# Attention and low-rank feed-forward layer on eight cores: value products all in bf16 parts, with half of the low parts of P subtracted by GpSimd, first splits and last tiles in another order

## What was changed

- Odd groups use the bf16 parts too: 12 matmuls, with a low part of P of their own. GpSimd makes it for the even groups, VectorE for the odd ones, into two buffers. All tiles of V are evicted as two bf16 parts.
- The first 20 pieces get a buffer each (in the room of the attention tiles) and are loaded at once, and their splits are placed along the first projection. One K/V slot fewer (5 for 6).
- The first feed-forward block (32 of the 128 steps) is woven into output tiles 12 to 15; its buffers move to `wsum` and `totl`. The normalisation of the rows moves from VectorE to ScalarE, with its factor from GpSimd.

```diff
-KV_SLOTS, Q_SLOTS, STG, OST = 6, 3, 3, 4
+KV_SLOTS, Q_SLOTS, STG, OST = 5, 3, 3, 4
+FM = 32
+EARLY = 20
...
-            self.put("p", a)
+            self.put("pa", a)
+            self.put("s", a)
...
                 if k == len(part) // 3:
-                    self.put("s", a)
+                    self.put("pb", b)
...
-            for a, b in ((0, ph), (1, ph), (0, pl)):
...
+        order = [(par, a, False) for par in range(2) for a in range(2)]
+        if w.wide(i):
+            order += [(0, 0, True), (1, 0, True)]
+        else:
+            order[2:2] = [(0, 0, True)]
+            order.append((1, 0, True))
...
+            p = (self.pl[i % 2] if low else self.ph[G % P_SLOTS])[:, par]
+            if low and not told:
+                e.wait_ge(s["v_pl" if w.wide(i) else "g_pl"], self.pl_no[G])
...
+    def low(self, e, G, name):          # by pool for "pa" (even), by dve for "pb" (odd)
-        if w.wide(i):
-            return
         if G >= 2:
             e.wait_ge(s["t_pv"], G - 1)
         if i < 4 * g:
             e.wait_ge(s["a_exp"], 2 * G + 2)
-            e.tensor_tensor(self.plf, self.p32f[b], self.phf[b], ALU.subtract).then_inc(s["v_pl"], 1)
+            e.tensor_tensor(self.plf[low], self.p32f[b], self.phf[b], ALU.subtract).then_inc(s[name], 1)
...
-        for n in range(STG):
+        for n in range(EARLY + STG):
             self.sp_stage(e, n)
...
-        self.flush()
-        end = []
+        steps = [self.ffn_step(m) for m in range(5, FM)]
+        end = [steps.pop(0) for k in range(4)]
         for ti in range(12, 16):
-            end += self.tile_out(ti)
+            for n, f in enumerate(self.tile_out(ti)):
...
+                end.append(f)
+                if n % 3 == 2 and (ti, n) <= (15, 8) and (ti, n) != (12, 20):
+                    end.append(steps.pop(0))
...
             elif kind == "ln2":           # now in act, before in dve
+                e.activation(out=x, in_=x, func=AF.Identity, bias=m[:, 4:5],
+                             scale=m[:, 3:4]).then_inc(s["a_x1"], 1)
```

More of the change, by code:

```diff
@@ L65, in wide @@
         return i % 2 == 1
-    def wide_tile(self, key):
-        return key[0] == "v" and self.wide(key[4] // 2)
     def put(self, *item):
@@ L75, in put @@
         self.items.append(item)
-        if item[0] in ("lo", "bmx", "bd2", "nc", "res", "tl") or item[0] == "ev" and self.wide_tile(item[1]):
+        if item[0] in ("lo", "bmx", "bd2", "nc", "res", "tl"):
             self.closed.add(self.bank[item[1:]])
@@ L89, in loads @@
             self.kv_next += 1
-            self.items.append(("kv", self.kv_next - 1))
+            if 2 <= self.kv_next - 1 < 5:
+                self.after(5 * (self.kv_next - 2), "kv", self.kv_next - 1)
+            else:
+                self.items.append(("kv", self.kv_next - 1))
         while self.q_next < min(self.q_free, 32):
@@ L119, in run @@
         self.put(*item)
-        if k == "ev" and self.wide_tile(item[1]):
-            self.after(1, "st", *item[1:])
-        elif k == "ev":
+        if k == "ev":
             self.after(1, "lo", *item[1:])
@@ L147, in run, with ffn_step, f @@
             self.after(1, "tl", *item[1:])
+        elif k == "fg":
+            self.after(1, "fl", item[1])
+        elif k == "fl":
+            self.after(2, "fu", item[1])
+    def ffn_step(self, m):
+        def f():
+            if m % 2 == 0 and self.ws:
+                self.do_split(self.ls_no[self.ws.pop(0)])
+            self.put("fh", m)
+            self.after(1, "fg", m)
+        return f
     def open(self, key):
@@ L220, in next_chunk @@
         for k in range(4):
-            self.after(2 + 3 * k, "ha", self.ls_no[("x", n, k)])
+            self.after((18 if x == 0 else 2) + 3 * k, "ha", self.ls_no[("x", n, k)])
     def weights(self, kind, lag):
@@ L273, in norm_rows @@
     def norm_rows(self, ti):
+        lag = 8 if ti < 12 else 3
         self.after(2, "ln", ti)
-        self.after(3, "ln2", ti)
-        self.after(4, "x1s", ti)
+        self.after(lag, "ln2", ti)
+        self.after(lag + 1, "x1s", ti)
         if ti not in (11, 15):
@@ L317, in merge @@
             assert (("bd", self.units[u][0], g),) in self.bank
+            for x in [x for x in self.later if x[1][0] == "kv" and x[1][1] <= self.slot0[u] + g]:
+                self.later.remove(x)
+                self.run(x[1])
             self.settle()
@@ L343, in merge @@
             self.value(gs[-1])
-        for f in end:
+        for n, f in enumerate(end):
+            if n in (2, 5, 8, 11):
+                self.do_split(self.ls_no[self.ws.pop(0)])
+            if ("n6", 31) in self.items and ("al", 12) not in self.items:
+                self.put("al", 12)
+            if n >= 13 and n % 3 == 1:
+                self.ffn_step(n // 3 - 4)()
+                self.step()
             f()
@@ L382, in build @@
         order += [("wo", i) for i in range(8)] + [("u1", i) for i in range(2)]
-        order += [("v1", 0), ("u2", 0), ("v1", 1), ("u2", 1), ("v2", 0), ("v2", 1)]
-        order += [(w, k) for k in range(2, 8) for w in ("v1", "u2")]
+        self.ws = [(w, k) for k in range(8) for w in ("v1", "u2")] + [("v2", 0), ("v2", 1)]
+        order += self.ws
         self.ls = [(t, None) for t in order]
@@ L391, in build @@
         self.after(1, "xs", 0)
-        rest = [t for t in order[5:20]]
+        at = [1, 6, 9, 13, 14, 15, 16, 17, 18, 21, 24, 26, 28, 29, 31]
         for n, f in enumerate(pro):
-            if rest and n >= 0:
-                self.do_split(self.ls_no[rest.pop(0)])
+            for k, m in enumerate(at):
+                if m == n:
+                    self.do_split(5 + k)
             f()
@@ L411, in build @@
                 self.merge(st, fill, head=14 if g == 0 else 8)
-        self.flush()
-        end = []
+        steps = [self.ffn_step(m) for m in range(5, FM)]
+        end = [steps.pop(0) for k in range(4)]
         for ti in range(12, 16):
-            end += self.tile_out(ti)
[L417 to L421, removed]
+            for n, f in enumerate(self.tile_out(ti)):
+                if ti == 15 and n == 11:
+                    end += [steps.pop(0) for k in range(4)]
+                if ti == 15 and n == 13:
+                    end += steps[:-2]
+                    del steps[:-2]
+                if ti == 15 and n in (17, 21):
+                    end.append(steps.pop(0))
+                end.append(f)
+                if n % 3 == 2 and (ti, n) <= (15, 8) and (ti, n) != (12, 20):
+                    end.append(steps.pop(0))
+        assert not steps
+        for f in end:
             f()
             self.step()
-        for t in ws:
+        for t in list(self.ws):
             self.do_split(self.ls_no[t])
@@ L488, in __init__ @@
         self.rowb = al("rowb", [128, 1024])
-        self.wsum = al("wsum", [128, 2, 2, 512])
+        self.wsumb = al("wsum", [128, 4096], BF16)
+        self.wsum = self.wsumb.bitcast(F32).rearrange("p (s h q) -> p s h q", s=2, h=2)
         self.totb = [al(f"tot{i}", [128, 2048], BF16) for i in range(2)]
@@ L518, in __init__ @@
         self.yt = [cut(A, 8 + 4 * i, 4).bitcast(F32) for i in range(2)]
-        self.h32 = [cut(A, 16 + 2 * i, 2).bitcast(F32) for i in range(4)]
-        self.hh = [cut(A, 16 + 2 * i, 2).rearrange("p (t two) -> p t two", two=2)[:, :, 1] for i in range(4)]
-        self.hl = [cut(A, 24 + i, 1) for i in range(4)]
+        hb = self.wsumb.rearrange("p (i t) -> p i t", i=4)
+        self.h32 = [hb[:, i].bitcast(F32) for i in range(4)]
+        self.hh = [hb[:, i].rearrange("p (t two) -> p t two", two=2)[:, :, 1] for i in range(4)]
+        self.hl = [self.totl[i // 2][:, i % 2] for i in range(4)]
         self.q2 = cut(A, 28, 4).rearrange("p (a h t) -> p a h t", a=2, h=2)
@@ L525, in __init__ @@
         self.v32 = [cut(Bb, 8 * i + 4, 4).bitcast(F32).rearrange("p (t d) -> p t d", t=8) for i in range(KV_SLOTS)]
-        self.qt = [cut(Bb, 48 + 2 * i, 2).rearrange("p (h t) -> p h t", h=2) for i in range(Q_SLOTS)]
-        self.p32 = [cut(Bb, 54 + 8 * i, 8).bitcast(F32).rearrange("p (s h q) -> p s h q", s=2, h=2)
+        self.qt = [cut(Bb, 40 + 2 * i, 2).rearrange("p (h t) -> p h t", h=2) for i in range(Q_SLOTS)]
+        self.p32 = [cut(Bb, 46 + 8 * i, 8).bitcast(F32).rearrange("p (s h q) -> p s h q", s=2, h=2)
                     for i in range(P_SLOTS)]
-        self.ph = [cut(Bb, 54 + 8 * i, 8).rearrange("p (s h q two) -> p s h q two", s=2, h=2, two=2)[:, :, :, :, 1]
+        self.ph = [cut(Bb, 46 + 8 * i, 8).rearrange("p (s h q two) -> p s h q two", s=2, h=2, two=2)[:, :, :, :, 1]
                    for i in range(P_SLOTS)]
[L531 to L534, removed]
+        self.p32f = [cut(Bb, 46 + 8 * i, 8).bitcast(F32) for i in range(P_SLOTS)]
+        self.phf = [cut(Bb, 46 + 8 * i, 8).rearrange("p (n two) -> p n two", two=2)[:, :, 1] for i in range(P_SLOTS)]
+        self.plf = [cut(Bb, 70 + 4 * i, 4) for i in range(2)]
```

(161 more changed lines are left out.)

25 lines of the change are left out of this document (10 added, 15 removed).

## What the kernel has to compute

```python
qkv = einsum('btc,oc->bto', x, qkv_w) + qkv_b
att = softmax(causal(q @ k.T / 8)); out = att @ v
x = layernorm(x + out @ out_w.T + out_b)
H = gelu((x @ U1) @ V1 + b1)
x = layernorm(x + (H @ U2) @ V2 + b2)
```

## The kernel as it stood

| what | value |
|---|---|
| the profiled execution | 2462.21 us, span 2460.7 us (core 2; the cores span 2435.0 to 2460.7) |
| PE, DVE, ACT, POOL busy | 2318.0, 1578.6, 1000.5, 121.6 us |
| chain of waits: PE, DMA, issue, DVE | 83%, 7%, 3%, 3% |
| sum of P, 128x2048 f32 (DVE, L1231) | x144, 330.5 us, mean 2295 ns |
| low part of P, 128x2048 (DVE, L1245) | x96, 219.6 us, mean 2287 ns |
| P x V in f32 (PE, L915) | x1280, 241.1 us |
| P x V in bf16 parts (PE, L922) | x1920, 218.7 us |
| 1800 to 1900 us: PE, DVE, POOL busy | 95.08, 91.28, 15.88 us |
| add on POOL, 128x1024 f32 (L1365) | x16, mean 2462 ns |

### Profiler output for the unedited kernel

How to read it: one execution, slowest core, us unless ns; L and a number is a source line. 1 busy time by engine, 2 the same in 40 slices (tenths; PEclk the granted TensorE clock), 3 DMA queues, 4 the chain that set the end, 5 groups by cost and what they waited for, 6 DMA issues and landing times.

```text
span 2460.7 us, 40190 instructions; the slowest of 8 cores (2435.0 to 2460.7 us)
## 1 busy us (share of the span) xinstructions
PE 2318.0 (94%) x14440; PEld 997.2 (41%) x14440; DVE 1578.6 (64%) x1557; ACT 1000.5 (41%) x1270; POOL 121.6 (5%) x108
## 2 busy tenths in 40 slices
PE   4799999999999999999999999999999888999997
PEld 1344444444443444444444444434343434444443
DVE  3325566869787888755577678788788652243343
ACT  3324444456455555433444445554444232222221
POOL 0000000000000000000000000011011112020210
PEclk9899999999999999999999999999999989999999
DMA  7765364355335231252631524153322261010111
GB/s 203 206 190 190 121 224 145 108 191 182 118 98 202 94 125 44 61 180 86 215 120 44 188 95 129 52 184 121 95 91 56 65 196 69 1 69 18 52 61 43
DMA packets 181985, 291.09 MB, mean 118 GB/s; under 512 B 42912, under 2 KB 121888, under 8 KB 178720
## 3 DMA queue, kind: packets, MB, share of 16 engines
q1 hardware_dynamic: 181792, 288.52, 36.6%
HBM read 196.21 MB, written 92.27 MB: 117 GB/s over the span
## 4 chain that ended last, share of the span: by engine, by line
PE 83%; DMA 7%; issue 3%; DVE 3%; ACT 2%; POOL 1%; SPq 1%; DVEq 0%; ACTq 0%; POOLq 0%
PE S L889 14%; PE F L771 9%; PE F L772 9%; PE F L773 9%; PE O L915 8%; PE O L922 7%; PE O L771 6%; PE O L772 5%; PE O L773 5%; PE S L771 3%; PE S L773 3%; PE S L772 3%; DMA stg<-x_fullT 2%; DMA stg<-qkv_wT 2%; DMA vs_scr<-arA 1%
## 5 line engine op out<-in xcount | busy, mean ns | idle before, releaser
L1113 ACT ACTIVATE arB<-S,mneg 128x1024 f32<-128x1024 f32 (+6 forms) x640 | 583.0, 964 | 539.0 <-PE S L889 294.8
L771 PE MATMUL F<-arA 128*128 128x512 bf16 x1064 | 411.8, 387 | 52.3 <-DVE arA L1140 21.5
L889 PE MATMUL S<-arB 64*128 64x512 bf16 (+7 forms) x3840 | 410.9, 343 | 26.3 <-ACT arB L1113 24.7
L772 PE MATMUL F<-arA 128*128 128x512 bf16 x1064 | 410.4, 386 | 0.0
L773 PE MATMUL F<-arA 128*128 128x512 bf16 x1064 | 409.7, 385 | 0.0
L1231 DVE TENSOR_TENSOR wsum<-wsum,arB 128x2048 f32<-128x2048 f32 x144 | 330.5, 2295 | 4.6 <-ACT arB L1113 0.3
L1245 DVE TENSOR_TENSOR arB<-arB 128x2048 bf16<-128x2048 f32 x96 | 219.6, 2287 | 108.1 <-ACT arB L1113 108.1
L889 PEld LDWEIGHTS S<-arB 64*128 64x128 bf16 x3840 | 149.4, 94 | 302.6 <-issue 201.7
L915 PE MATMUL O<-arB 128*64 128x512 f32 (+4 forms) x1280 | 241.1, 498 | 0.0
L922 PE MATMUL O<-arB 128*64 128x512 bf16 (+3 forms) x1920 | 218.7, 362 | 4.6 <-DVE arB L1250 2.7
L1307 DVE TENSOR_TENSOR arA<-arA 128x512 bf16<-128x512 f32 x128 | 93.3, 736 | 202.2 <-ACT arA L1036 197.5
(11 more groups left out here) (114 smaller groups left out, 2203.2 us busy)
## 6 DMA issues: line engine op xcount, KB each, us to landing
arB<-ks_scr SPq DMA_DIRECT2D x80, 512.0 KB, 4.4
arB<-vs_scr SPq DMA_DIRECT2D x80, 512.0 KB, 5.6
xs_scr<-arA SPq DMA_DIRECT2D x12, 2048.0 KB, 10.5
arA<-xs_scr SPq DMA_DIRECT2D x12, 2048.0 KB, 9.5
stg<-x_fullT SPq DMA_DIRECT2D x32, 512.0 KB, 6.0
ks_scr<-arA SPq DMA_DIRECT2D x64, 256.0 KB, 2.7
vs_scr<-arA SPq DMA_DIRECT2D x64, 256.0 KB, 3.3
stg<-qkv_wT SPq DMA_DIRECT2D x24, 512.0 KB, 4.9
```

Of the source, the lines that this page charges most:

```text
L771: e.matmul(out, lh, rh, start=start, stop=False)
L772: e.matmul(out, lh, rl, start=False, stop=False)
L889: last = e.matmul(self.S[par][:, h, q0:512], kt[hp, a], qt[hp, b, q0:512], start=(a + b == 0), stop=(a == 1 and d < 0))
L1113: e.activation(out=self.p32[G % P_SLOTS][:, par, :, q0:512], in_=self.S[par][:, :, q0:512], func=AF.Exp, bias=self.mneg[:, u:u + 1], scale ...
```

## On the chip

New time over old: 1.0574, so slower.

The changed kernel takes 2604.74 us (median of 4 runs, fastest 2600.12) against 2462.49; the ratio of comparable runs is 1.0574, 95% interval 1.0543 to 1.0604: 142 us slower. In some runs of every kernel here the cores of one die have a lower granted clock and take longer; ratios leave such runs out, and where each run had one such die, the other is read alone.

The account below looks back on a forecast made before the run. TensorE bounded the attention stages before; turns of GpSimd and VectorE were to replace it. 2462 - 28 - 25 - 20 + 186 = 2575 us, lowered to 2540 for diagonal groups; range 2405 to 2635.

Parts of the forecast that it names:

- GpSimd and VectorE take turns: Attention stages: VectorE operations on two SBUF inputs stand still during GpSimd's; a full pair has 11.2 us of turns, PE about 9.
- attention term: Attention stages: about 216 us lost to turns, perhaps 30 spared, so 186 added; about 20 of bf16's 53 us kept.
- 30 spared: Attention stages: perhaps 30 of the 216 us are not lost, where VectorE reads PSUM while GpSimd works.
- PE's saving kept: Attention stages: only about 20 of the 53 us from bf16 products remain, since PE no longer bounds these stages.
- GpSimd's low part: Attention stages: a low part of 2048 columns takes GpSimd about 4.6 us, twice its add of 1024 columns.
- the last one: Attention stages: diagonal groups may hide more of the loss, so the summed 2575 us was lowered to 2540.
- the sum's 2575 us: Whole kernel: 2462 less 28 (start), 25 (last tiles) and 20 (bf16 products), plus 186 for turns.
- Start and end: Start: loading first pieces at once returns about 28 of 47 idle us; last tiles: feed-forward steps fill about 25 us.
- The saving of the bf16 products: Value product: an odd group made of bf16 parts saves 0.47 us, about 53 us over 96 full and 64 diagonal groups.

## Review

### Why the prediction came out as it did

The forecast was 2540 us, slower by over 2%; 2604.74 was measured.

**The main cause, as forecast: GpSimd and VectorE take turns.** Its premise was that VectorE stands still on an operation with two SBUF inputs while GpSimd works, and that a full pair of groups (two groups of 256 keys that are not on the diagonal) then has more turns than PE has work. Shown: with GpSimd's subtraction in place the same 144 sums of P take 3481 ns instead of 2295, and it is those that meet work of GpSimd that are longer (4.14 us in the mean for 2.28, all cores). With the subtraction cut to 128 of 2048 columns and every wait kept, the kernel falls from 2604.74 to 2406.99 us (one run). With TensorE not waiting for GpSimd's results at all, the slowest core of the die whose clock was not lowered still takes 2583 to 2590 us. So it is the length of GpSimd's operation that costs, and in the first seven of the eight attention stages, which lose 127 us, it costs through VectorE: TensorE and the Exp on ScalarE wait there for GpSimd for 0.3 us at the most, on any core.

**The size of the attention term came out near in sum, by errors that offset each other.** It said 18 us more for each of the 8 units (pairs of heads) with g = 3, 9 for g = 2 and none below, 216 in all, less 30 spared and 20 of PE's saving kept: 166. The trace has 103.1 us for g = 3, 71.6 for g = 2 and 5.6 for the rest: 180. GpSimd's low part was put at 4.6 us, twice its f32 add of 1024 columns; it takes 3.60 us (whether the subtraction, the bf16 operand or the bf16 output makes it shorter, no run shows). Against that stand two things that the sum left out. One is the clock: PE stops for want of work, and the stretches at 1.2 GHz grow, so PE's busy time at that level went from 49 to 139 us (median of the cores, from the clock and matmul records). At 2.4 GHz the 90 us would be 45, an estimate of the most that the clock added. The other is that GpSimd is late itself in the last attention stage. It works in order, and a low part stood there behind an add that waited 16.1 us for a transfer; PE waited 44 to 49 us for GpSimd in that stage, which lost 53.3 us. That the sum came near in spite of both is luck.

**The step that failed was the last one**, from the sum's 2575 us down to 2540 "as diagonal groups may hide more". No row stood behind it, and the attention stages together lost more than the 166 us, not less: the stages with g = 1, where two pairs of four are diagonal, lost 9.7 us where none was forecast. The start and the last tiles, below, make the other part of the distance from 2575 us to the measured time.

**Start and end were too high.** Forecast: 28 and 25 us back; measured 19.3 and 14.0. At the start the idle of PE before the first attention stage has these two large pieces in the changed kernel, core 2:

```profile
PE F L808 <- DVE arA L1205: 16.2, 1, 16.2
PE F L808 <- DVE arA L1298: 15.8, 1, 15.8
```

The first is the first piece on its way. The second is new in kind; the chain of waits of that stretch leads to it:

```profile
43.57 0.68 SPq L769
44.81 0.93 SPq L691
45.84 0.69 SPq L699
46.63 15.73 DMA qs_scr<-arA
63.03 0.69 ACT arA L1158
64.23 0.76 DVE arA L1298
65.24 0.59 PE F L808
```

SPq is SyncE's queue, and L769 are the loads of the first pieces. 23 loads at once keep it busy from 2.92 to 44.8 us, the store of the first projected tile is issued only at 46.63 and lands 15.7 us later, and until then its buffer can't be evicted into. The gaps in the loads were filled, and one was opened behind the stores. Around the last tiles (last Exp to 33rd Gelu) PE's idle time fell from 27.6 of 216 us to 16.3 of 201, and the clock rose from 0.94 to 0.98 (the kernel before, then the changed one):

```profile
1928.00:2144.00 216.00, 188.44 (x884) 86.43 (x878) 91.54 (x122) 55.10 (x76) 28.81 (x24) 0.94 0.31 94
```

```profile
2083.00:2284.00 201.00, 184.71 (x874) 85.67 (x891) 84.15 (x118) 62.12 (x85) 37.29 (x33) 0.98 0.33 101
```

The forecast had taken nearly the whole gap for fillable. What is left is mostly the second feed-forward block waiting for VectorE's subtraction (12.1 us of PE's waits there).

**The saving of the bf16 products was too high too.** 0.47 us for each odd group was read from starts within a pair of one bf16 and one f32 group; a pair all in bf16 takes 2.79 us where that one took 3.17, so 0.38. Even with GpSimd's operation cut to a sixteenth, the kernel is only 11 us faster than the changed kernel with the odd groups back in f32 (one run of 2406.99 against a median of 2418.0 us). With all low parts made by VectorE, none by GpSimd, they cost more than they bring: 2498.32 us. So no division of the low parts that was run here pays for itself; what the change gained was its start and its end, 2418.0 us with the value product left as it was, 0.981 of the time before.

What stays open: how much of the 180 us is standing still and how much is the clock that follows from it was worked out from records, not run by itself. And of the 53.3 us of the last attention stage, how much is VectorE standing still and how much is GpSimd being late.

### What to carry to other kernels

Before work goes from VectorE to GpSimd, add both engines' operations on two SBUF tensors up as one queue, for each stage by itself: GpSimd's 3.60 us beside three operations of 2.2 us come to 10.2 us, with about 1 us of VectorE's other work on top, in a period that PE would have run in about 9 us. An idle engine is no spare capacity if it holds what the busy one needs; a look at how long a VectorE operation takes while GpSimd works (1.62 us for 0.69) tells it from a single row. Look also at what the idle engine already has in its own order of work: a result that others wait for can stand behind an operation that waits for a transfer, as in the last stage here. And an f32 matmul that spares a second engine a subtraction can be the cheaper one, even when its own engine is the bound (2418.0 us with it, 2498.32 with bf16 parts and all low parts on VectorE).

### What the runs showed of the hardware

- GpSimd's subtraction of 2048 columns with a bf16 second operand and a bf16 output took 3.60 us at the least of its 96 times, where two f32 adds of 1024 columns take 4.7. "GPSIMD Engine Reference" of the Trainium skill, section "Elementwise — side-by-side cycle accounting", has 4497 ns for an f32 add of 2048; the f32 rows here agree within 5%, the subtraction in mixed types is a fifth shorter.
- The standing still goes both ways and can cover the whole operation: GpSimd's subtraction of 3.60 us went up to 5.74 us behind a VectorE operation, VectorE's of 2.22 us up to 5.71 behind GpSimd. Evictions with one PSUM and one SBUF input, begun during GpSimd's work, took 0.75 us at the most (90 of them).
- Short stops of PE go before a fall of its clock: in stage (0,3) of the changed kernel (core 2) it fell nine times to 1.2 GHz, each time behind a stop of PE of 1.9 to 5.8 us, and the stage's mean went from 0.99 to 0.94. Over the whole kernel, core 2 had 0.979 before, 0.957 changed, and 0.985 with GpSimd's operation cut.
